# Sums of the middle products of three convolution runs: from VectorE to TensorE, their pixels by ScalarE

**Profile.** The page is one execution under the profiler, slowest core; times in us unless marked ns, Lnnn a source line. Parts: engine busy times, 40 slices in busy tenths (PEclk is TensorE's granted clock), DMA queues, the critical chain, the costliest instruction groups (busy, mean ns, idle before and its releaser), DMA issues. The chain is left out here.

```text
span 365.8 us, 6375 instructions; the slowest of 8 cores (362.0 to 365.8 us)
## 1 busy us (share of the span) xinstructions
PE 330.5 (90%) x2368; PEld 242.8 (66%) x2368; DVE 253.7 (69%) x598; ACT 182.0 (50%) x320; POOL 101.0 (28%) x121
## 2 busy tenths in 40 slices
PE   0987889999999999999999998999999977798994
PEld 0477779899988878876865754655545875484222
DVE  2999978979879578678688789889321478691023
ACT  2655456254444545545545565565799039622001
POOL 6000033669593470421500311101010137300000
PEclk9998799999999999999999999999999999999999
DMA  6820101200000001001000029619500199359802
GB/s 121 245 73 3 36 2 37 91 0 2 1 3 30 0 2 29 2 1 31 0 5 25 0 69 285 254 65 298 241 0 3 48 311 361 125 216 288 301 3 115
DMA packets 8030, 34.02 MB, mean 93 GB/s; under 512 B 1344, under 2 KB 1984, under 8 KB 4800
## 3 DMA queue, kind: packets, MB, share of 16 engines
q1 hardware_dynamic: 8000, 33.62, 28.5%
HBM read 32.57 MB, written 1.05 MB: 92 GB/s over the span
## 5 line engine op out<-in xcount | busy, mean ns | idle before, releaser
L1492 DVE TENSOR_REDUCE mpart<-ps 128x1 f32<-128x512 f32 (+2 forms) x144 | 87.0, 638 | 21.1 <-PE ps L846 18.7
L1218 ACT ACTIVATE ex<-ps 128x512 f32<-128x512 f32 (+1 forms) x136 | 74.1, 586 | 53.5 <-PE ps L868 42.8
L775 PE MATMUL ps<-cp,w2s 128*128 128x256 f32 (+1 forms) x576 | 93.0, 298 | 4.2 <-DVE w2s L1340 2.6
L775 PEld LDWEIGHTS ps<-cp,w2s 128*128 128x128 f32 x576 | 81.4, 195 | 16.6 <-issue 7.8
L846 PE MATMUL ps<-kst,qst 128*128 128x512 f32 (+2 forms) x144 | 55.2, 403 | 0.4 <-DVE qm L1515 0.2
L868 PE MATMUL ps<-qm,kst 128*128 128x512 f32 (+2 forms) x144 | 51.9, 394 | 0.8 <-DVE qm L1515 0.3
L898 PE MATMUL ps<-ex,vs 128*17 128x512 f32 (+2 forms) x288 | 38.2, 562 | 0.2 <-ACT ex L1218 0.2
L775 PE MATMUL ps<-xp,w1s 128*128 128x256 f32 (+1 forms) x252 | 34.4, 287 | 2.4 <-DVE xp L1425 2.4
L846 PEld LDWEIGHTS ps<-kst,qst 128*128 128x128 f32 x144 | 26.5, 189 | 14.2 <-ACT ex L1218 5.3
L775 PEld LDWEIGHTS ps<-xp,w1s 128*128 128x128 f32 x252 | 31.9, 189 | 4.2 <-DVE xp L1425 2.8
L868 PEld LDWEIGHTS ps<-qm,kst 128*128 128x128 f32 x144 | 25.9, 188 | 12.6 <-ACT ex L1218 6.9
(11 more groups left out here) (206 smaller groups left out, 528.6 us busy)
## 6 DMA issues: line engine op xcount, KB each, us to landing
wa<-in_f SPq DMA_DIRECT2D x11, 1024.0 KB, 13.4
late<-in_f SPq DMA_DIRECT2D x6, 1024.0 KB, 14.8
xn<-in_x_nat SPq DMA_DIRECT2D x8, 256.0 KB, 3.3
zt<-in_f SPq DMA_DIRECT2D x2, 1024.0 KB, 6.6
T<-in_f SPq DMA_DIRECT2D x2, 1024.0 KB, 7.4
z<-in_f SPq DMA_DIRECT2D x2, 1024.0 KB, 11.1
xi<-in_x_cm SPq DMA_DIRECT2D x6, 320.0 KB, 3.1
T<-in_w SPq DMA_DIRECT2D x1, 1152.0 KB, 12.1
```

Of the source, the lines that this page charges most:

```text
L775: mm = pe.matmul(acc[:, a, dst, :], w[:, wi, dy, form, lo:lo + C], x[:, xi_, src, form, :], start=(m == wi == xi_ == 0), stop=(m >= HALF - ...
L1218: act.activation(ex[:, n % ESL, 0:w], ring(("exp", g, u))[:, 0:w], ACT.Exp).then_inc(e_out.sem, 1)
L1492: dve.tensor_reduce(mpart[:, g % 2, r, c:c + 1], ring(st)[:, 0:w], AX.X, ALU.max).then_inc(smax.sem, 1)
```

**Old kernel.**

| | us |
|---|---|
| median of 2 runs | 369.9 (366.74 and 373.07) |
| the profiled execution, its own time | 367.92 |
| its span, first to last instruction, slowest core | 365.8 |
| span of the other cores | 362.0 to 365.4 |

**Reference program.**

```python
c1 = conv_same(jax.nn.elu(x), W1, b1)         # 3x3, 128 -> 128 channels, x is (4, 64, 64, 128)
c2 = conv_same(c1, W2, b2)                    # 3x3, 128 -> 256 channels
a, b = jnp.split(c2, 2, axis=-1)
c3 = a * jax.nn.sigmoid(b)
f = c3.reshape(B, N, C)
q = f @ Wq + bq; k = f @ Wk + bk; v = f @ Wv + bv
... # causal attention over 4096 tokens, W3, residual; then a second layer:
... # layer norm, (x x^T) x, layer norm, expert choice (top 8) and feed-forward, residual
```

**Change tried.** TensorE adds m1 and m2 to the "own" bank of the runs c1 0, 1, 2 with products by the identity and, for -m2, by a negated identity, all in float32. ScalarE makes the negated identity and writes these runs' pixels from the "own" bank. The order of the head changes, with it the place of `scales` (the scaling of the projection weights).

```diff
-SUMS_BY_DVE = (("c1", 0), ("c1", 1), ("c1", 2), ("c2b", 0), ("c2a", 0))
+SUMS_BY_PE = (("c1", 0), ("c1", 1), ("c1", 2))
+SUMS_BY_DVE = (("c2b", 0), ("c2a", 0))
...
-    ("exp_x", 2), ("copy_m", "c1", 0), ("elu", 2), ("forms_x", 2), ("high_x", 2), ("add_m", "c1", 0), ("pixels", "c1", 0),
-    ("low_x", 2), ("copy_m", "c1", 1), ("forms_c", 0), ("high_c", 0), ("w2_forms", 1), ("low_c", 0),
-    ("w2_sums", 1), ("add_m", "c1", 1), ("pixels", "c1", 1), ("w2_sum_low", 1), ("forms_c", 1), ("copy_m", "c1", 2),
-    ("exp_x", 3), ("elu", 3), ("high_c", 1), ("low_c", 1), ("w2_own", 0),
-    ("add_m", "c1", 2), ("pixels", "c1", 2), ("w2_forms", 0), ("masks",), ("w2_sums", 0), ("w2_own_low", 0),
-    ("w2_sum_low", 0), ("copy_m", "c2b", 0), ("add_m", "c2b", 0), ("pixels", "c2b", 0), ("forms_x", 3),
-    ("tanh", 0), ("copy_m", "c2a", 0), ("high_x", 3), ("add_m", "c2a", 0), ("low_x", 3), ("pixels", "c2a", 0), ("scales",),
-    ("forms_c", 2), ("high_c", 2), ("low_c", 2),
+    ("negated",), ("copy_m", "c1", 0), ("exp_x", 2), ("w2_forms", 1), ("elu", 2), ("forms_x", 2), ("pixels", "c1", 0),
+    ("w2_sums", 1), ("high_x", 2), ("forms_c", 0), ("copy_m", "c1", 1), ("high_c", 0), ("low_x", 2), ("low_c", 0),
+    ("pixels", "c1", 1), ("w2_own", 0), ("forms_c", 1), ("w2_sum_low", 1), ("exp_x", 3), ("copy_m", "c1", 2), ("high_c", 1),
+    ("w2_forms", 0), ("elu", 3), ("low_c", 1), ("w2_sums", 0), ("w2_own_low", 0), ("masks",), ("pixels", "c1", 2),
+    ("w2_sum_low", 0), ("forms_x", 3), ("copy_m", "c2b", 0), ("high_x", 3), ("forms_c", 2), ("add_m", "c2b", 0),
+    ("pixels", "c2b", 0), ("low_x", 3), ("scales",), ("high_c", 2), ("tanh", 0), ("copy_m", "c2a", 0), ("add_m", "c2a", 0), ("pixels", "c2a", 0),
+    ("low_c", 2),
...
@@ conv, TensorE
-                                       start=(m == wi == xi_ == 0), stop=(m >= HALF - 2 and wi == 1),
+                                       start=(m == wi == xi_ == 0),
+                                       stop=(m >= HALF - 2 and wi == 1 and not (half == "own" and (k, g) in SUMS_BY_PE)),
                                        skip_group_check=True)
+                if m == HALF - 1 and half == "own" and (k, g) in SUMS_BY_PE:
+                    pe.wait_ge(s_neg, 1)
+                    pe.wait_ge(m_copied.sem, m_copied.at(run_index[(k, g)]))
+                    bank, m1, m2 = conv_bank((k, g, half)), mc[:, 0:GT // 2], mc[:, GT // 2:]
+                    pe.matmul(bank.rearrange("p (a n) -> p a n", a=2), ident, m1.unsqueeze(1).broadcast_to([128, 2, GT // 2]),
+                              start=False, stop=False, skip_group_check=True)
+                    pe.matmul(bank[:, 0:GT // 2], ident, m2, start=False, stop=True, skip_group_check=True)
+                    mm = pe.matmul(bank[:, GT // 2:], identn[:, :], m2, start=False, stop=True, skip_group_check=True)
                 if m == HALF - 1:
                     mm.then_inc(cmm.sem, 1)
...
@@ copy_m, ScalarE
-                if n:
-                    act.wait_ge(m_added.sem, m_added.at(n - 1))
+                if n > len(SUMS_BY_PE):
+                    act.wait_ge(*sums_at(n - 1))
+                elif n:
+                    act.wait_ge(cmm.sem, cmm.at(cmm_index[(*run_order[n - 1], "own")]))
...
+            def negated():
+                act.wait_ge(s_con, 16)
+                act.activation(identn[:, :], ident, ACT.Copy, scale=-1.0).then_inc(s_neg, 1)
+
+            def pixels(k, g):
+                if (k, g) not in SUMS_BY_PE:
+                    return
+                act.wait_ge(cmm.sem, cmm.at(cmm_index[(k, g, "own")]))
+                if g:
+                    act.wait_ge(c_forms_out.sem, c_forms_out.at(g - 1))
+                act.activation(crow[:, :, 1:1 + IW].rearrange("p r (t a) -> p a r t", a=2),
+                               conv_bank((k, g, "own")).rearrange("p (a r t) -> p a r t", a=2, t=PAIRS_W), ACT.Identity,
+                               bias=cols[:, 0:1]).then_inc(pix_out.sem, 1)
...
@@ pixels, VectorE
+                if (k, g) in SUMS_BY_PE:
+                    return
```

More of the change, by code:

```diff
@@ L378, in program @@
         identr = sb("identr", [128, 128], F32R)
+        identn = sb("identn", [128, 128])
         vsel = sb("vsel", [128, DV], F32R)
@@ L481, in program @@
         s_masks = semaphore("masks_in")
+        s_neg = semaphore("identity_negated")
         s_w3 = semaphore("w3_summed")
@@ L521, in program, with sums_at @@
         cmm_index = {k: n for n, k in enumerate(conv_order)}
+        def sums_at(n):
+            return m_added.sem, m_added.at(n - len(SUMS_BY_PE))
         midx = {k: n for n, k in enumerate(misc_order)}
@@ L1253, in _ @@
             stages = {"w1_high": w1_high, "w1_sums": w1_sums, "w2_own": w2_own, "w2_sums": w2_sums, "masks": masks_high, "small": small, "ready": ready,
-                      "exp_x": exp_x, "high_x": high_x, "copy_m": copy_m, "high_c": high_c, "tanh": tanh, "qkv": qkv,
+                      "exp_x": exp_x, "high_x": high_x, "copy_m": copy_m, "negated": negated, "pixels": pixels, "high_c": high_c, "tanh": tanh, "qkv": qkv,
                       "exp": exponentials,
@@ L1428, in pixels @@
             def pixels(k, g):
+                if (k, g) in SUMS_BY_PE:
+                    return
                 n = run_index[(k, g)]
-                dve.wait_ge(m_added.sem, m_added.at(n))
+                dve.wait_ge(*sums_at(n))
                 dve.wait_ge(cmm.sem, cmm.at(cmm_index[(k, g, "own")]))
@@ L1809, in add_m @@
             def add_m(k, g):
-                if (k, g) not in SUMS_BY_DVE:
+                if (k, g) not in SUMS_BY_DVE and (k, g) not in SUMS_BY_PE:
                     add_sums(pool_e, k, g)
```

**Forecast.** The head was taken as bound by TensorE waiting for operands from nearly always busy VectorE, later stages by TensorE itself. Identity products of 5.1 us less 7.9 us lost gave -2.8 us, from 367.9 to 365.0 us, range 361.5 to 369.5.

**Outcome.** Change in run time: -1.0%.

| | before | after |
|---|---|---|
| median, us | 367.46 (12 runs) | 363.11 (13 runs) |
| ratio, after to before | | 0.9898, 95% interval 0.9873 to 0.9923 |
| the profiled execution, its own time, us | 367.92 | 363.04 |
| span of the slowest core, us | 365.8 | 360.9 |
| median span of the eight cores, us | 362.35 | 358.0 |

The kernel is faster by 1.02%, some 3.7 us (0.0102 x 367.46). That is clear of the noise and under 2%. The ratio and the last row use undisturbed runs only, so the ratio isn't the quotient of the two medians. The last row is the median over the spans of all eight cores in these runs (of the kernel before, those made beside the experiments), and is steadier than the time of the slowest core.

The account below looks back on a forecast made before the run.

Parts of the forecast that it names:

- Where the gain is read: Behind the head: first gate and first projection start about 3 us sooner, TensorE's later work is unchanged, most reaches the end.
- The sum: TensorE in the head: 5.1 us of added products less 7.9 us of waits and slow clock, -2.8 us.
- The term of 7.9 us: TensorE in the head: 5.0 us of waits for second-convolution weights and low parts of x, plus 2.9 us slow clock.
- The other term: TensorE in the head: identity products add 1,024 full-precision columns a run, 1.7 us each, 5.1 us for three runs.
- the clock as a gain: Second convolution: 36 products take 7.4 us at slow clock, the next 36 4.51; keeping the gap short recovers 2.9 us.
- 5.2 us off VectorE are 5.2 us off its chain: Head: additions and pixel writes of three runs, 5.2 us, lie on VectorE's chain to the weights and low parts of x.
- The way to the other side: Head: identity products delay pixels, forms and second convolution; gap and low clock stay, 5.1 us fall on the path, about 373 us.

**Why the prediction was right, and where its steps failed.**

**The cause.** In the head, VectorE's chain of forms, low parts and weights set when TensorE could go on. The change takes 5.2 us of additions and pixel writes from it, and a new order of steps uses that time. Measured: the kernel went from 367.46 to 363.11 us, ratio 0.9898 (0.9873 to 0.9923), and the fourth run of the first convolution, with which the head ends, starts at 41.3 instead of 45.7 us (medians of eight cores). Neither part does it alone: the moved sums in the old order gave a ratio of 0.9991 (0.9955 to 1.0028), the new order with the sums on VectorE 0.9969 (0.9934 to 1.0003), both together 0.9898. A lower TensorE clock hid a part of the first of these: on cores with a mean granted clock of at least 0.996 the moved sums alone bring 1.75 us (a median span of 360.65 instead of 362.4 us) of the 4.25 us of the whole change (358.15). The new order alone brings 0.9 us on the median core.

**Where the gain is read.** The prediction said that the first gate and projection come about 3 us sooner and that most of it reaches the end. It is 4.0 us at the first projection (49.7 to 45.7) and 4.35 us at the end of the median core in the two profiled executions, 4.1 us over many runs (362.4 to 358.3). The attention behind is bound by TensorE, which does the same work as before, and gives nothing back.

**The sum, sized too small.** The prediction set 5.1 us of identity products against 7.9 us of lost time on TensorE, -2.8 us, giving 365 us; measured 3.7 us less and 363.1 us. The term of 7.9 us held only the two largest waits, 5.0 us, and 2.9 us of half clock. From the first product to the fourth run, TensorE took 32.0 us on the profiled core before (16.87 to 48.91), of which five runs at 4.5 us each need 22.5: 9.5 us were lost, so 1.6 us of smaller gaps were left out, chiefly two waits of 0.7 us for low parts. The other term, 5.1 us for the identity products, was close: the first product after them comes 1.54 us later than it would (32.86 - 31.32 in the changed kernel), 4.6 us for three. With these, 4.6 - 9.5 = -4.9 us on that core, one of the two that got their data late; on a core that got its data early in both kernels (14.48 to 45.08, then 13.78 to 40.93) it is 30.6 to 27.2, -3.4 us. Both terms erred the same way, towards too small a gain. A sum over all of TensorE's lost time holds here because the changed kernel leaves it without gaps; the 2.9 us of slow clock in it couldn't be won by themselves (next).

**A step that failed: the clock as a gain.** The prediction added 2.9 us of slow clock to what could be won back. By itself it was worth nothing. With eight products put in the gap of the kernel before, the ratio was 1.0008 (0.9969 to 1.0047). On a core whose clock so stayed at 1.00 in it the second convolution's products ended sooner, then waited 2.05 us for weights from VectorE, and the fourth run began at 45.16 us, against 45.10 at half clock. The slow products ran under the shadow of VectorE's chain. The trace of the kernel before shows it too: its cores had the slow clock at different products, and from the first product of the second convolution to the fourth run of the first it is 14.75 to 14.84 us on all eight. Where 12 products took 2.90 instead of 1.65 us, the wait behind them was 0.72 instead of 1.98 us, so of waits and slow clock the one grows as the other shrinks, and the prediction added both. Only when that chain is short does the full clock count, and then it comes with it, since no gap is left: the granted clock is 1.00 on all eight cores of the changed kernel's head, where it was 0.50 to 0.58 at 34 to 38 us before.

**A step that failed: 5.2 us off VectorE are 5.2 us off its chain.** The prediction said that what is taken "lies on VectorE's chain". With the sums moved and the order as before it did so only in part, 1.75 us at full clock: the first run's additions and pixels (1.72 us) had filled a wait for ScalarE's high parts, and became a wait of 1.35 to 3.13 us, 2.39 on one core at full clock. Of this 1.3 us is ScalarE's own write; the rest is there because the write has to wait for the first run's last product, which the identity products put off. With two halves of the weight sums of the second convolution moved into such holes the ratio was 0.9957 (0.9927 to 0.9987), but at equal clock that is 0.3 us (360.65 to 360.4 us for a core), and the whole new order 2.5 us.

**The price on TensorE.** The 5.1 us of identity products were counted in full against the whole lost time. They aren't what binds, however: without the identity products at all the ratio was 0.9886 (0.9837 to 0.9936), hardly better than 0.9898, the median core ended 1.3 us sooner, and TensorE waited for VectorE again, 2.2 us on one core. In the changed head the two are balanced to about a microsecond. This is also why ScalarE's part matters: with the pixels of the three runs written by VectorE, 2.6 us more for it, the ratio was 0.9962 (0.9929 to 0.9996).

**The way to the other side** (pixels and forms come late, the gap before the second convolution stays, 373 us) didn't happen: the second convolution follows the identity products with no gap.

**What stays open.** Which moves of the order bring its 2.5 us wasn't tried one by one, nor whether the place of the scaling of the projection weights does anything. The traces point to the low parts of the fourth x group: with the sums moved and the old order TensorE waits 1.3 to 1.4 us for them, since VectorE first adds the middle products of the run before, and in the changed kernel it doesn't wait. It is also open whether the lower clock of 0.81, which hid part of what the moved sums bring alone, has to do with the kernel or with the chip: the moved sums in the old order, on one chip, have 20 of 72 core spans with a mean clock of at least 0.996, the same with two steps moved, on another chip, 59 of 80.

**What to carry to other kernels.**

Work taken from an engine that is nearly always busy shortens its chain by the whole amount only if the next steps of that engine are ready: read, for each step removed, what the following step waits for, and move ready work into the hole in the same change. An idle or slow-clocked engine has time to give, but a clock that falls behind a wait costs nothing as long as another engine's chain sets the next start; compare cores of one trace that had it at different products, or fill the gap, before counting it. Before a small difference between two variants is put down to their code, compare the granted clocks in the stage, and take cores of equal clock. Where two engines are nearly balanced, stop counting one engine's price and look at which is late by a microsecond.

**What the runs showed of the hardware.**

A 128x512 product in float32 appears as two instructions that together take 0.86 us from start to the next product's start (31.32 to 32.18 us), one of 256 columns 0.44 us. The three products that add the middle products of a run to a bank, 1,024 columns, put off what follows by 1.54 us on TensorE. On VectorE the additions of a run took 0.84 us and its pixels 0.88 us; ScalarE's write of the pixels takes 0.74 us.

The granted clock was 0.50, the lower of the two levels, in the kernel before after waits of 1.97 and 1.98 us in the second convolution (core 1), and 12 products that took 1.65 us at full clock on one core took 2.90 us on another. The Trainium skill, "TensorE: Matmul & The Clock Gate", Part 1, has the clock fall back to half rate when the array has been idle. The trace agrees as far as the fall comes behind waits.

Unexpected was a clock of 0.81 in the head, in some runs only. With the sums moved and the old order, cores 0 to 3 had it from about 16 to 31 or 33 us, and 36 products and their identity products took 6.9 us there instead of 6.0 (20.63 to 27.53 on core 1, 20.66 to 26.70 on core 6, at full clock); cores 4 and 5 had it for a part of 16 to 24 us, cores 6 and 7 not at all. Neither profile of before or of the changed kernel shows it in the head. The Trainium skill, "TensorE: Matmul & The Clock Gate", Part 1, names a clock of 13/16 (0.81) to which a peak-current limiter takes a whole die once three of its cores run dense products, and which it holds while the load lasts. The value agrees. Here the clock came back to 1.00 while all cores went on, and only two of the four cores of the other die had it. On core 1 (the third figure from the end is the granted clock):

```profile
20.60:25.80 5.20, 5.20 (x39) 5.16 (x38) 3.42 (x7) 3.10 (x4) 0.00 (x0) 0.81 0.10 36
...
34.10:42.90 8.80, 8.80 (x74) 8.58 (x72) 7.97 (x17) 5.64 (x11) 0.00 (x0) 1.00 0.13 39
```
